# Values computed in two column halves, with the loop's side work rearranged

**Trace summary.** The page is one execution under the profiler, slowest core; times in us unless marked ns, Lnnn a source line. Parts: engine busy times, 40 slices in busy tenths (PEclk is TensorE's granted clock), DMA queues, the critical chain, the costliest instruction groups (busy, mean ns, idle before and its releaser), DMA issues.

```text
span 322.2 us, 5757 instructions; the slowest of 8 cores (318.8 to 322.2 us)
## 1 busy us (share of the span) xinstructions
PE 296.9 (92%) x2200; PEld 247.5 (77%) x2200; DVE 166.6 (52%) x390; ACT 120.1 (37%) x332; POOL 74.4 (23%) x85
## 2 busy tenths in 40 slices
PE   6989769899899989989999999999998879999994
PEld 2658558799788978979988898875984366999993
DVE  4444577645776564586475445526334345244535
ACT  2465323544435444445544535445331142101010
POOL 2437140700521170044053013004540200000000
PEclk9999959999999999999999999999999999999999
DMA  6829970100010010000000000000049999100000
GB/s 149 234 78 295 318 253 0 44 4 2 0 48 0 2 49 2 0 2 0 2 0 2 3 0 2 1 2 0 2 133 331 336 327 369 71 1 3 0 2 13
DMA packets 5189, 24.81 MB, mean 77 GB/s; under 512 B 821, under 2 KB 1250, under 8 KB 3882
## 3 DMA queue, kind: packets, MB, share of 16 engines
q1 hardware_dynamic: 5162, 24.44, 23.9%
HBM read 24.34 MB, written 0.10 MB: 76 GB/s over the span
## 4 chain that ended last, share of the span: by engine, by line
PE 76%; DVE 9%; DMA 4%; ACT 4%; issue 3%; SPq 1%; POOL 1%; DVEq 0%; POOLq 0%; ACTq 0%
PE bank L511 10%; PE bank L777 10%; PE bank L564 6%; PE bank L562 6%; PE bank L529 5%; PE bank L486 5%; PE bank L488 4%; PE bank L487 4%; PE bank L787 4%; DMA mask<-in_mask 4%; PE bank L499 4%; PE bank L648 3%; DVE XN L967 2%; PE bank L638 2%; PE bank L535 2%
## 5 line engine op out<-in xcount | busy, mean ns | idle before, releaser
L826 ACT ACTIVATE P<-bank,nmax 100x361 f32<-100x361 f32 x64 | 35.4, 559 | 51.9 <-DVE nmax L996 51.9
L511 PEld LDWEIGHTS bank<-v,PTs 128*100 128x100 f32 (+1 forms) x384 | 37.1, 169 | 17.2 <-issue 8.9
L511 PE MATMUL bank<-v,PTs 128*100 128x64 f32 (+1 forms) x384 | 42.0, 258 | 8.6 <-DVE PTs L1002 6.8
L359 POOL TENSOR_TENSOR RS<-MV,nhalf 100x1 f32<-100x1 f32 x18 | 10.2, 564 | 160.8 <-DVE MV L964 154.4
L777 PEld LDWEIGHTS bank<-yT,w_raw 128*128 128x128 f32 x288 | 33.3, 192 | 0.5
L777 PE MATMUL bank<-yT,w_raw 128*128 128x100 f32 x288 | 33.3, 275 | 0.0
L996 DVE TENSOR_REDUCE nmax<-bank 100x1 f32<-100x361 f32 x64 | 31.0, 525 | 3.5 <-PE bank L529 3.5
L1002 DVE COPY PTs<-bank 128x300 f32<-128x300 f32 x32 | 15.0, 469 | 31.9 <-PE bank L499 31.8
L971 DVE TENSOR_TENSOR kT0L<-bank,kT0H 128x362 fp32r<-128x362 f32 x32 | 17.1, 535 | 26.5 <-ACT kT0H L808 26.4
L564 PE MATMUL bank<-cell,WF 128*128 128x100 f32 x168 | 25.6, 275 | 0.0
L562 PE MATMUL bank<-xT,WF 128*128 128x100 f32 x168 | 25.5, 274 | 0.0
(11 more groups left out here) (213 smaller groups left out, 608.2 us busy)
## 6 DMA issues: line engine op xcount, KB each, us to landing
w_raw<-in_wmoe SPq DMA_DIRECT2D x9, 1536.0 KB, 22.4
cT<-in_ctx_t SPq DMA_DIRECT2D x8, 362.0 KB, 5.0
WF<-in_wffn SPq DMA_DIRECT2D x1, 2048.0 KB, 11.7
w_raw<-in_w SPq DMA_DIRECT2D x6, 256.0 KB, 7.2
Wlat<-in_wlat SPq DMA_DIRECT2D x1, 768.0 KB, 13.7
X<-in_x SPq DMA_DIRECT2D x1, 600.0 KB
w_raw<-in_wo SPq DMA_DIRECT2D x1, 512.0 KB, 4.7
Wctx<-in_wctx SPq DMA_DIRECT2D x1, 512.0 KB, 12.7
```

What stands on the lines that cost most here:

```text
L511: m = pe.matmul(bank[7][0:S, h * DH:(h + 1) * DH], PTs[0:k, g % 2, i * S:(i + 1) * S], v0[0:k, b % 2, i, h * DH:(h + 1) * DH], start=i == ...
L826: act.activation(P[:, g % 3, 0:L], SBANK[g % AHEAD][0:S, 0:L], ACT.Exp, bias=nmax[:, g:g + 1], accum_out=esum[:, g:g + 1]).then_inc(expd, 1)
```

**Timings so far.**

| | before |
|---|---|
| time, median of 3 | 325.34 us |
| the profiled execution: its time, its span | 324.07 us, 322.2 us |
| TensorE (PE) busy | 296.9 us, 92% |
| VectorE (DVE) busy | 166.6 us, 52% |
| ScalarE (ACT) busy | 120.1 us, 37% |
| GpSimd (POOL) busy | 74.4 us, 23% |

**Task.**

```python
q = (x @ Wq).reshape(B, Sq, h, d).transpose(0, 2, 1, 3)
k = (context @ Wk).reshape(B, -1, h, d).transpose(0, 2, 1, 3)
v = (context @ Wv).reshape(B, -1, h, d).transpose(0, 2, 1, 3)
scores = jnp.einsum('bhid,bhjd->bhij', q, k) * scale
attn = jax.nn.softmax(scores, axis=-1)
out = jnp.einsum('bhij,bhjd->bhid', attn, v)
out = out.transpose(0, 2, 1, 3).reshape(B, Sq, h * d)
return out @ Wo + bo
...
def step(c, xt):
    ft = jax.nn.sigmoid(xt @ wf.T + c @ uf.T + bf)
    it = jax.nn.sigmoid(xt @ wi.T + c @ ui.T + bi)
    gt = jnp.tanh(xt @ wc.T + c @ uc.T + bc)
    c = ft * c + it * gt
```

**Modification.** Values: a pair of heads is computed with v as the weights (64 columns) and the transposed probabilities moving (100 columns); the heads of a pair go to the lower and the upper 64 output partitions, so that the result is transposed already. The output's four transposes are replaced by four of the inverted sums, spread over each head's 64 columns. Contexts of batches 2 to 7 are split by ScalarE (high) and VectorE (low) and no longer by GpSimd. The mask is built in GpSimd's round b = 2. Gates, K and Q products change their quarters, by the parity of b; `new_cell`, `x1_norm`, the statistics and `normalise` have other places in VectorE's order.

```diff
         esum = sb("esum", [S, HEADS0 + H1])
-        osb = sb("osb", [S, 2, I0])
+        spare = sb("spare", [128, 2, I0])
+        osb = spare[0:S, :, :]
+        inverse, inverse_t = spare[0:S, 0, :], spare[:, 1, 0:4 * S]
         oTh = sb("oTh", [128, 2, 4, S], R)
...
         kT0 = [sb(n, [128, 2, 4, LE], R, early) for n in ("kT0H", "kT0L")]
+        oT0 = sb("oT0", [128, 4 * S], F, early)
         v0 = sb("v0", [128, 2, LT, I0], F, early)
...
             n = b + 1
-            table = {(0, 0): [("v", b, 2), ("ot", b - 1)], (0, 1): [("k", b, 2), ("q", b, 1), ("gc", b - 2)],
-                     (1, 0): [("xt", n), ("wo", b - 1)], (1, 1): [("k", b, 3), ("k", n, 0)],
-                     (2, 0): [("v", n, 0), ("x1", b - 1)], (2, 1): [("q", n, 0), ("gf", b - 1)],
-                     (3, 0): [("k", n, 1)], (3, 1): [("v", n, 1), ("gi", b - 1)]}
-            keys = [key for key in table[c, place] if 0 <= key[1] < NB and (key[0] not in ("xt", "q") or key[1] % 2 == 0)]
+            first = [[("v", b, 2)], [("xt", n), ("wo", b - 1)], [("v", n, 0), ("x1", b - 1)], [("k", n, 1)]]
+            if b % 2 == 0:
+                second = [[("k", b, 2), ("q", b, 1)], [("k", b, 3), ("gc", b - 2)], [("k", n, 0), ("gf", b - 1)]]
+            else:
+                second = [[("k", b, 2), ("gc", b - 2)], [("k", b, 3), ("k", n, 0)], [("q", n, 0), ("gf", b - 1)]]
+            second.append([("v", n, 1), ("gi", b - 1), ("ot", b)])
+            keys = [key for key in (second if place else first)[c] if 0 <= key[1] < NB and (key[0] not in ("xt", "q") or key[1] % 2 == 0)]
             if place == 1 and c and b == 2:
...
         FIRST0 = [("k", 0, 1), ("v", 0, 0), ("v", 0, 1)]
-        AFTER0 = [("ot", NB - 1), ("gc", NB - 2), ("wo", NB - 1)] + [("kt", i) for i in range(LT)] + [(n, NB - 1) for n in ("x1", "gf", "gi", "gc")]
+        AFTER0 = [("gc", NB - 2), ("wo", NB - 1)] + [("kt", i) for i in range(LT)] + [(n, NB - 1) for n in ("x1", "gf", "gi", "gc")]
...
                 return "dve"
-            return "act" if key[0] in ("x1", "gf", "gi", "gc", "kv", "kt") else "both"
+            return "act" if key[0] in ("ot", "x1", "gf", "gi", "gc", "kv", "kt") else "both"
...
-            def split_ct(b):
-                s = b % 2
-                pool.wait_ge(ld_ct[s], 16 * (b // 2 + 1))
-                pool.wait_ge(ct_split, b)
-                if b >= 2:
-                    pool.wait_ge(j1, J1.done(("k", b - 2, H0 // 2 - 1)))
-                own_result(pool.tensor_tensor(cTs[0][:, s, :, :], cT[:, s, :, :], unit[:, 0:1].unsqueeze(2).broadcast_to([128, 2, LE]), ALU.mult))
-                pool.tensor_tensor(cTs[1][:, s, :, :], cT[:, s, :, :], cTs[0][:, s, :, :].bitcast(F), ALU.subtract).then_inc(ct_split, 1)
+            def split_ct1():
+                pool.wait_ge(ld_ct[1], 16)
+                pool.wait_ge(ct_split, 1)
+                own_result(pool.tensor_tensor(cTs[0][:, 1, :, :], cT[:, 1, :, :], unit[:, 0:1].unsqueeze(2).broadcast_to([128, 2, LE]), ALU.mult))
+                pool.tensor_tensor(cTs[1][:, 1, :, :], cT[:, 1, :, :], cTs[0][:, 1, :, :].bitcast(F), ALU.subtract).then_inc(ct_split, 1)
...
-            pool.wait_ge(ld_mask, 16)
-            pool.memset(maskb[:, L:LP], -BIG).then_inc(mask_set, 1)
-            pool.memset(maskb[:, LP:NK1], 0.0).then_inc(mask_set, 1)
-            pool.tensor_scalar(maskb[:, 0:L], mask8[:, :], BIG, -BIG, ALU.mult, ALU.add).then_inc(mask_set, 1)
             for b in range(NB):
                 ahead = b % 2 == 0 and b + 2 < NB
+                if b:
+                    power1(b - 1)
                 if ahead:
                     power0(b + 2)
-                if b:
-                    power1(b - 1)
                 if b == 1:
...
                     power(rstdc[:, :], mvc[:, :, 1], LT).then_inc(crs, 1)
-                if b + 2 < NB:
-                    split_ct(b + 2)
                 if ahead:
...
                     choose_t(b - 1)
+                if b == 2:
+                    pool.wait_ge(ld_mask, 16)
+                    pool.memset(maskb[:, L:LP], -BIG).then_inc(mask_set, 1)
+                    pool.memset(maskb[:, LP:NK1], 0.0).then_inc(mask_set, 1)
+                    pool.tensor_scalar(maskb[:, 0:L], mask8[:, :], BIG, -BIG, ALU.mult, ALU.add).then_inc(mask_set, 1)
                 if b == NB - 1:
...
-            def values0(g):
-                b, h = divmod(g, H0)
-                if h == 0:
+            def values0(p):
+                b, c = divmod(p, H0 // 2)
+                if c == 0:
                     for i in range(LT):
                         emptied(("v", b, i))
-                pt_wait(g)
-                if h == 0 and b:
-                    pe.wait_ge(normed, b)
+                    if b:
+                        pe.wait_ge(normed, b)
+                pt_wait(2 * p)
+                pt_wait(2 * p + 1)
                 for i, k in enumerate((128, 128, LR)):
-                    m = pe.matmul(bank[7][0:S, h * DH:(h + 1) * DH], PTs[0:k, g % 2, i * S:(i + 1) * S],
-                                  v0[0:k, b % 2, i, h * DH:(h + 1) * DH], start=i == 0, stop=i == LT - 1)
-                m.then_inc(pvd, 1)
+                    for e in range(2):
+                        h = 2 * c + e
+                        m = pe.matmul(bank[7][e * DH:(e + 1) * DH, c * S:(c + 1) * S], v0[0:k, b % 2, i, h * DH:(h + 1) * DH],
+                                      PTs[0:k, e, i * S:(i + 1) * S], start=i == 0, stop=i == LT - 1)
+                        if i == LT - 1:
+                            m.then_inc(pvd, 1)
...
                         pe.wait_ge(wv_split, 1)
+                    if i == 0:
+                        pe.wait_ge(ct_split, b + 1)
                     cH, cL = (t[:, b % 2, :, i * 128:i * 128 + n] for t in cTs)
...
                 elif name == "ot":
-                    pe.wait_ge(normed, b + 1)
-                    m = turn_rows(dst, osb[:, b % 2, :], 4)
+                    pe.wait_ge(recd, b + 1)
+                    m = turn_rows(dst, inverse, 4)
                 elif name == "wo":
...
                         pe.wait_ge(wo_split, 1)
-                    emptied(("ot", b))
+                    pe.wait_ge(otl, b + 1)
                     for c in range(4):
...
                     score0(p + 1)
-                values0(2 * p)
-                values0(2 * p + 1)
+                values0(p)
                 for key in around0(p, 1):
...
+            def high_ct(b):
+                s = b % 2
+                act.wait_ge(ld_ct[s], 16 * (b // 2 + 1))
+                act.wait_ge(j1, J1.done(("k", b - 2, H0 // 2 - 1)))
+                copy(cTs[0][:, s, :, :], cT[:, s, :, :]).then_inc(ct_high, 1)
             act.wait_ge(ld_ct[0], 16)
...
                 copy(PTs[:, g % 2, 0:LT * S], bank[4 + g % 2][:, 0:LT * S]).then_inc(pt_a, 1)
+            def out_high(b):
+                act.wait_ge(normed, b + 1)
+                copy(oTh[:, b % 2, :, :], chunks(oT0[:, :], 4)).then_inc(oth, 1)
...
                 elif name == "ot":
-                    copy(oTh[:, s, :, :], chunks(src[:, 0:4 * S], 4)).then_inc(h1, 1)
+                    copy(inverse_t[:, :], src[:, 0:4 * S]).then_inc(e1a, 1)
                 elif name == "gf":
...
             for p in range(HEADS0 // 2):
+                b, c = divmod(p, H0 // 2)
                 turned(2 * p)
+                if p and p % (H0 // 2) == 0:
+                    out_high(p // (H0 // 2) - 1)
                 for key in around0(p, 0):
...
                     beside(key)
+                if c == 2 and b + 2 < NB:
+                    high_ct(b + 2)
+            out_high(NB - 1)
             for key in AFTER0:
...
+            def low_ct(b):
+                s = b % 2
+                dve.wait_ge(ct_high, b - 1)
+                dve.wait_ge(ct_split, b)
+                dve.tensor_tensor(cTs[1][:, s, :, :], cT[:, s, :, :], cTs[0][:, s, :, :].bitcast(F), ALU.subtract).then_inc(ct_split, 1)
             def put_bias(b):
...
-            def normalise(b):
+            def sums_inverted(b):
                 g0 = b * H0
...
                 own_result(dve.reciprocal(esum[:, g0:g0 + H0], esum[:, g0:g0 + H0]))
-                dve.wait_ge(pvd, g0 + H0)
-                dve.tensor_tensor(osb[:, b % 2, :].rearrange("p (h d) -> p h d", d=DH), bank[7][0:S, :].rearrange("p (h d) -> p h d", d=DH),
-                                  esum[:, g0:g0 + H0].unsqueeze(2).broadcast_to([S, H0, DH]), ALU.mult).then_inc(normed, 1)
+                dve.tensor_copy(inverse[:, :].rearrange("p (h d) -> p h d", d=DH),
+                                esum[:, g0:g0 + H0].unsqueeze(2).broadcast_to([S, H0, DH])).then_inc(recd, 1)
...
                                              op0=ALU.mult, op1=ALU.subtract).then_inc(e1v, 1)
-                elif name == "ot":
-                    low(key, oTl[:, s, :, :], chunks(src[:, 0:4 * S], 4), oTh[:, s, :, :]).then_inc(e1v, 1)
                 elif name == "wo":
...
                     m.then_inc(e1v, 1)
```

(44 more changed lines are left out.)

**After the run.** The edit saved 2.8% of the run time.

The changed kernel takes 318.11 us, median of 6 runs; the kernel before took 328.62 us, also the median of 6, among them the three ahead of the prediction (325.34 us). Two of the changed kernel's runs, of 353 and 337 us, had one die at a lower clock, and the ratio leaves such runs out. It is 0.9721, 95% interval 0.9658 to 0.9784: 2.8% faster, about 9 us, where 305 us with a range of 297 to 314 us was forecast. One core in eight sets the time, and the cores' spans now lie further apart: 308.3 to 315.7 us in the profiled execution, 318.8 to 322.2 us before. The two profiled executions are 6.5 us apart by their spans; the kernel before was profiled in an execution of 324.07 us, while its six runs took 325.25 to 332.23 us, so the medians lie further apart.

The account below looks back on a forecast made before the run. TensorE, busy 92% of the span, was taken to bound the attention loop. From 325.3 us, 13 us for the values, 4.5 for the start and 3.5 for loop waits gave 304, say 305 us, range 297 to 314 us.

Parts of the forecast that it names:

- Price of the values: Values in the attention loop: two heads take an estimated 0.8 us instead of 1.20, saving 13 us in all.
- Loop waits: Attention loop: earlier statistics and new_cell behind the PTs copy remove most of TensorE's waits, gaining 3.5 us.
- Start: Kernel's start: mask moves out of the way, about 2 us of idle time return; net gain with clock 4.5 us.
- The way to slower: Values: halves do not overlap, loads stay exposed, 130 ns a record, about 329 us in all; chance of slower 0.03.

**Why the prediction missed its range.**

The direction was right and the size wrong: 20 us were forecast, 9 measured. The main cause of the measured 2.8% is the attention loop, 174.1 us before and 162.1 us after, and it is the work of halves and moves together. With the halves alone the loop took 173.2 us (median of the cores) and the kernel was no faster, ratio 1.02; with the moves alone 168.6 us, ratio 0.996; with both 162.1 us. What kept the gain small is named step by step below: the values' gain stopped at waits, the stall at the start grew, and the tail got slower.

**Price of the values: right, but for the gain that reaches the end.** The step said 1.20 us for two heads becomes 0.8 us, 13 us in all. In the chain it became 0.67; counted from start to start, two heads take 1.09 us before and 0.67 after, 0.42 us less, so 32 pairs free 13 us of TensorE, as forecast. That the total fits is partly luck: the price before was taken 0.11 us too high and the one after 0.13 us too high. The cause is the sharing of the array by the two column halves. The second head's records start 7 ns behind the first's, and in one half they follow at 86 ns, against 88 ns before, so the narrower weights give next to nothing by themselves. With one head's products behind the other's the same twelve records took 0.89 us, and there too the second head began 0.23 us behind the first, which alone takes 0.49 us from its first record's start to its last. The Trainium skill (TensorE: Matmul & The Clock Gate, Part 3: Packing small matmuls — row/col tiling) says that products in distinct column groups overlap, with 2.38 times for three of 32 columns each. The trace agrees in kind: 0.67 us for two heads instead of 1.09.

The step that failed put all 13 us on the path. In the first quarters they went into the wait at the start. In the loop the change beats the kernel with the moves alone by 0.37 to 0.42 us in three quarters of four. In the quarter with a batch's first values it gains at most 0.05 us: there the values wait for the copy of v, which ended at 125.09 us in one batch, with the first weight load at 125.27 us. In the fourth batch it loses 0.7 us. The sum is 6.5 us in the loop where 26 pairs at 0.42 would be 11.

**Loop waits: the rows were read, not their cause.** The step had earlier statistics and `new_cell` behind the copy remove 3.5 us. The moves alone gave 5.5 us. It said of the contexts' split only that ScalarE and VectorE have room for it. But that move is what keeps GpSimd from slowing VectorE: with the split back on GpSimd in the changed kernel, one addition of VectorE took 2.01 us instead of 0.43, TensorE waited 2.47 us for the copy behind it, and the loop took 5 us more. Nor did the step say that the halves themselves lengthen the waits: before, the first head's values needed only ScalarE's copy, and ran while VectorE's was late; with alternating halves both heads wait for both copies. With the halves alone, the waits for VectorE's copy came to 8.0 us between 60 and 210 us, against 1.9 us before; moving `new_cell` behind the copy, and nothing else, left 0.9 us and shortened two batches from 52.0 to 49.35 us. VectorE was late because one of its operations, 0.37 us by itself, took 1.77 us beside GpSimd's subtraction for the next context. Behind the copy an operation of `new_cell` was still slowed, to 1.59 us, but no value waited for it. The Trainium skill (SBUF — State Buffer, Terms) says that these two engines share a port pair that one holds for a whole instruction. The trace agrees: the 1.77 us operation ends at 147.95 us, 0.22 us behind the 2.21 us subtraction.

**Start: the step that failed in its sign.** It forecast 4.5 us of gain, with 2 us of idle time coming back. The wait was moved and not removed: ScalarE stood 5.84 us for batch 2's context, which landed at 42.05 us, and TensorE waited 5.48 us for ScalarE's copy, against 4.5 us before, and then ran at half clock as before. The stretch with the wait takes 13.2 us on the slowest core and 12.1 before. The profile before had the landing time: on seven of its eight cores GpSimd waited for this context, until 39.4 to 42.9 us. ScalarE's copy for the context stands ahead of its copies to PTs, so everything behind had to wait for that landing. What shows it: with that one transfer issued ahead of the weights, the stretch took 7.0 us on most cores and the kernel 313.6 us instead of 318.1. The score of b1c1 (batch 1, second quarter) then starts 5.5 us earlier than in the kernel before, so the forecast 4.5 us were within reach. With the split back on GpSimd and the transfer where it was, the stretch took 7.0 to 8.5 us as well; but then the loop took 167.2 us, since VectorE's operations grow beside GpSimd's.

**Tail: not in the sum.** The last stretch was taken as unchanged. On three of eight cores, the slowest among them, it took 103.5 us instead of 99.4, with the clock at 1.2 GHz for some 10 us of it; before, three cores had 3.4 us of it there and took 100.2 to 100.4 us, and the other five 98.7 to 98.8 us. So some 0.6 us of the loss are there at full clock too. Ahead of its fall TensorE was busy 2.67 of 4 us. With four unused matmuls in its gaps it was busy 3.48 us there, the clock stayed at 2.4 GHz, no core took more than 99.5 us, and the kernel took 315.7 us. The Trainium skill (TensorE: Matmul & The Clock Gate, What's actually happening) calls low the default and says that activity releases it; the trace agrees, as with 3.48 us busy instead of 2.67 the clock did not fall. Why the dip fell on these three cores, while another with 2.75 us busy kept its clock, and why it was longer than before, was not settled. Nor was the tail the only thing to set the time: one core without the dip there was at 315.6 us, because it started late and had half clock at the start and in the loop. No run has both the early transfer and the filled tail.

The account in one line, slowest core against slowest: loop -12.0, first stretch -0.2, start +1.1, tail +4.7, together -6.4, against 6.5 us between the two spans. Term by term, the values gave 6.5 us in the loop where 13 were forecast, the other moves 5.5 us there where 3.5 were, the stretches up to b1c1 lost 0.9 us where 4.5 were to be gained, and the tail lost 4.7 us where nothing was put down.

**The way to slower** assumed no sharing, 130 ns a record, 329 us. The price did not come: records of one half follow at 86 ns, and the two halves share the array, 0.67 us for twelve records.

**What to carry to other kernels.**

A cheaper instruction on the busiest engine is worth little until those that feed it keep up: alternating two operands' products makes both wait for the later copy, so look at what stands ahead of that copy in its engine's order, and on which engine. Before a job goes to another engine, ask when its input lands and what is queued behind it there; a transfer that becomes urgent by the move has to be issued earlier as well. Where the slowest of several cores sets the time, look at every core's clock, since a serial stretch with gaps can give back what the loop has gained.

**What the hardware showed that was not expected.**

- An operation of VectorE on 128x200 elements took 0.37 us, and 1.77 us while GpSimd subtracted 128x724 elements; that subtraction took 1.73 us in the median and up to 2.5 us in the kernel before. Where an operation of `new_cell` was slowed beside the subtraction, it ended 0.22 or 0.23 us behind it. VectorE's copy out of a PSUM bank beside the same subtraction took its usual 0.46 us.
- Two column halves share the array for fp32 products with 100 moving columns: 0.67 us for twelve records alternating, and 0.89 us in turn, where the second head's records still start 0.23 us behind the first's.
- The same program on eight cores of one chip ended between 308.3 and 315.7 us; cores with half clock in the tail took 4 us more there than their neighbours.
